# Layer 1's first expert products ahead of its routing, and layer 2's heads with transposed scores

**Profiler page.** How to read it: one execution, slowest core, us unless ns; L and a number is a source line. 1 busy time by engine, 2 the same in 40 slices (tenths; PEclk the granted TensorE clock), 3 DMA queues, 4 the chain that set the end, 5 groups by cost and what they waited for, 6 DMA issues and landing times.

```text
span 569.9 us, 7862 instructions; the slowest of 8 cores (562.3 to 569.9 us)
## 1 busy us (share of the span) xinstructions
PE 483.5 (85%) x2575; PEld 303.3 (53%) x2575; DVE 342.8 (60%) x981; ACT 255.2 (45%) x598; POOL 66.1 (12%) x140
## 2 busy tenths in 40 slices
PE   0988799999999879789999999588999575978966
PEld 0566444443443345435455555356888375866765
DVE  4685665777888625565456522547555367788862
ACT  2376486777777413401101110263344145776772
POOL 1110510111110111210322200110000100000000
PEclk9989999999999868869999999598899686899998
DMA  7910000000000396000211212400233300333100
GB/s 239 254 18 1 0 3 1 2 2 1 2 0 2 120 296 218 21 1 28 56 55 29 71 54 65 180 2 1 84 140 112 110 1 1 109 114 112 56 1 10
DMA packets 15757, 36.63 MB, mean 64 GB/s; under 512 B 4018, under 2 KB 5450, under 8 KB 15332
## 3 DMA queue, kind: packets, MB, share of 16 engines
q1 hardware_dynamic: 15716, 36.12, 19.6%
HBM read 35.93 MB, written 0.13 MB: 63 GB/s over the span
## 4 chain that ended last, share of the span: by engine, by line
PE 46%; DVE 16%; issue 15%; ACT 9%; PEld 5%; DVEq 4%; POOLq 2%; DMA 1%; PEldq 1%; SPq 1%; ACTq 0%; POOL 0%
PE bank L172 40%; PEld bank L172 5%; ACT area L2123 4%; DVE area L2168 3%; PE bank L382 1%; PE bank L1856 1%; PEldq L1121 1%; DVE tops L2147 1%; ACT area L484 1%; PE bank L277 1%; DMA order_pos<-in_order_pos 1%; POOLq L247 1%; ACT xn L262 1%; ACT area L769 1%; ACT area L2131 1%
## 5 line engine op out<-in xcount | busy, mean ns | idle before, releaser
L172 PE MATMUL bank<-area 128*128 128x512 bf16 (+5 forms) x758 | 159.3, 403 | 20.1 <-ACT area L769 5.0
L172 PE MATMUL bank<-xnT,ring 128*128 128x128 f32 (+2 forms) x592 | 136.2, 379 | 1.1 <-issue 0.7
L172 PEld LDWEIGHTS bank<-area 128*128 128x128 f32 (+4 forms) x758 | 71.0, 143 | 85.3 <-issue 20.6
L172 PEld LDWEIGHTS bank<-xnT,ring 128*128 128x128 f32 x592 | 91.0, 205 | 31.8 <-issue 25.5
L172 PE MATMUL bank<-ring,hT 128*128 128x256 f32 x248 | 62.5, 391 | 0.1
L867 DVE TENSOR_REDUCE neg_max<-bank 128x1 f32<-128x512 f32 x64 | 42.0, 687 | 30.3 <-PE bank L172 29.9
L2123 ACT ACTIVATE area<-bank,tau 128x256 f32<-128x256 f32 x96 | 44.2, 480 | 19.4 <-DVE tau L2181 15.4
L172 PEld LDWEIGHTS bank<-ring,hT 128*128 128x128 f32 x248 | 44.8, 190 | 12.1 <-issue 5.1
L869 DVE TENSOR_REDUCE sum_diff<-bank 128x1 f32<-128x511 f32 x64 | 41.4, 684 | 7.4 <-PE bank L172 6.3
L769 ACT ACTIVATE area<-bank,justice 128x512 f32<-128x512 f32 x64 | 44.8, 700 | 0.0
L768 ACT ACTIVATE area<-bank 128x512 f32<-128x512 f32 x64 | 38.7, 605 | 10.7 <-PE bank L172 10.6
(11 more groups left out here) (294 smaller groups left out, 618.2 us busy)
## 6 DMA issues: line engine op xcount, KB each, us to landing
ring<-in_gud SPq DMA_DIRECT2D x66, 384.0 KB, 4.5
area<-in_wqkv SPq DMA_DIRECT2D x2, 768.0 KB
area<-in_decay SPq DMA_DIRECT2D x1, 1024.0 KB
area<-in_wq SPq DMA_DIRECT2D x1, 1024.0 KB, 5.5
area<-in_wo SPq DMA_DIRECT2D x1, 1024.0 KB, 7.6
wo<-in_wo SPq DMA_DIRECT2D x3, 256.0 KB
x<-in_x SPq DMA_DIRECT2D x1, 512.0 KB, 4.2
area<-in_wk SPq DMA_DIRECT2D x1, 512.0 KB
```

Source lines behind the costliest of these rows:

```text
L172: return nc.tensor.matmul(o, l, r, start=start, stop=stop)
```

**Starting point.**

| | before |
|---|---|
| time, median of 2 runs | 568.82 us (568.72 to 568.92) |
| profiled execution | 571.81 us, span of its slowest core 569.9 us |
| TensorE busy, share of the span | 483.5 us, 85% |
| VectorE busy | 342.8 us, 60% |
| ScalarE busy | 255.2 us, 45% |
| 232.7 to 238.5 us (end of layer 1's projections): TensorE busy, granted clock | 2.38 of 5.8 us, 1.00 |
| 238.5 to 246.6 us (barrier to routing): the same | 5.79 of 8.1 us, 0.52 |
| 246.6 to 250 us (first expert product): the same | 3.35 of 3.4 us, 0.50 |
| 366.8 to 386 us (layer 2's projections): the same | 16.92 of 19.2 us, 0.87 |
| 395.6 to 402.5 us (in layer 2's heads): the same | 6.66 of 6.9 us, 0.52 |
| 402.5 to 439.8 us (in layer 2's heads): the same | 36.98 of 37.3 us, 1.00 |
| VectorE's maxima in layer 2's heads | 16 of 691 ns |

**Task.**

```python
# layer 1: linear attention with decay, and 8 experts (top 2) and a shared one
comb = zeros.at[tokens, topk_idx].add(topk_w)          # top 2 of softmax(x @ gate_w)
g = silu(x @ w_gate) * (x @ w_up)                      # for every expert
out = sum(g * comb @ w_down) + silu(x @ sw_gate) * (x @ sw_up) @ sw_down

# layer 2: 16 query heads of 16 wide on 4 key heads, causal softmax, and 8 experts (top 2)
attn = where(causal, -inf, q @ k.T * 16 ** -0.5)
out = softmax(attn) @ v @ wo
gate = minimum(x @ w_gate + b_gate, 7.0)
up = clip(x @ w_up + b_up, -7.0, 7.0)
act = (up + 1.0) * gate * sigmoid(gate * 1.702)
out = sum(scores * (act @ w_down + b_down))            # scores: softmax of the top 2 logits
```

**Modification.** Layer 1: the gate product of unit 0 stands before the turn of the last token tile and its up product behind it, both ahead of the barrier; the gate product of unit 1 stands before the routing's turn. The shift of the logits and their exponential move ahead of the barrier. VectorE does unit 0's gate and up between rank and combination.

Layer 2: the routing's shift, exponential, rank and combination move into the projections. The heads first make the scores of all heads as rows, for their maxima alone. The negated maxima are split in three bf16 parts, turned, copied, and written by three transfers into the first three rows of the queries' pieces (slot 0 of the pieces is now kept free for them, with ones on the keys' side). Then the scores are made again transposed (keys x queries, four heads of one key head at once), with the maximum already in them; their exponential goes to the product with v without a turn. This product has 17 stationary columns and 512 moving ones, and the four key heads write to four groups of output partitions. The sums are copied, turned and divided at the end. The expert units 0 and 1 lie among the rows, the rest among the transposed scores; ScalarE adds the biases of units 0 and 1.

The diff, cut to its core; the lines that it takes out of layer 2's heads are those shown above, and are left out.

```diff
+        BIASED = 2
+        def scalar_bias(act, u, which):
+            s, at = F, F_AT[2]
+            if which == 0:
+                act.wait_ge(s["gate_ready"], at["gate_ready"] + u + 1)
+            if which == 1:
+                wait(act, s["h_ready"], u, at["h_ready"])
+                act.wait_ge(s["up_ready"], at["up_ready"] + u + 1)
+            source, into = ((gate_bank(2), gl[:, u % 2, :]), (up_bank(2), up[:]))[which]
+            for i in range(UNIT):
+                last = act.activation(into[:, i * P:(i + 1) * P], source[:, i * P:(i + 1) * P], ACT.Identity,
+                                      bias=gu_bias[:, u * UNIT + i, which:which + 1])
+            last.then_inc(s["up_taken" if which else "gate_taken"], 1)
         def vector_gate(dve, n, u):
             s, at = F, F_AT[n]
             g = gl[:, u % 2, :]
-            if n == 2:
+            if n == 2 and u < BIASED:
+                dve.wait_ge(s["gate_taken"], at["gate_taken"] + u + 1)
+                dve.tensor_scalar(g, g, 7.0, None, ALU.min).then_inc(s["clipped"], 1)
...
-                bias = gu_bias[:, u * UNIT:(u + 1) * UNIT, 1:2].to_broadcast([P, UNIT, P])
-                dve.tensor_tensor(up[:].rearrange("p (c t) -> p c t", t=P),
-                                  up_bank(n)[:].rearrange("p (c t) -> p c t", t=P), bias, ALU.add)
-                dve.drain().then_inc(s["up_taken"], 1)
+                if u < BIASED:
+                    dve.wait_ge(s["up_taken"], at["up_taken"] + u + 1)
+                else:
+                    bias = gu_bias[:, u * UNIT:(u + 1) * UNIT, 1:2].to_broadcast([P, UNIT, P])
+                    dve.tensor_tensor(up[:].rearrange("p (c t) -> p c t", t=P),
+                                      up_bank(n)[:].rearrange("p (c t) -> p c t", t=P), bias, ALU.add)
+                    dve.drain().then_inc(s["up_taken"], 1)
                 dve.tensor_scalar(up[:], up[:], 7.0, -7.0, ALU.min, ALU.max)
...
+            pe.wait_ge(s["tok_ready"], NT - 1)
+            tensor_gate(pe, 1, 0)
             turn(NT - 1)
+            tensor_up(pe, 1, 0)
...
+            dve.wait_ge(J1["v_copied"], NT)
+            vector_shift(dve, 1, NT)
...
             out_T(NT - 1)
-            scalar_norm_memory(act)
+            scalar_route(act, 1, NT)
...
-            plan = behind["down", -1] + [("route",)]
-            for u in range(UNITS[1]):
+            plan = behind["down", -1] + [("gate", 1), ("route",), ("down", 0)] + behind["down", 0] \
+                + behind["gate", 1] + [("up", 1)] + behind["up", 1] + [("down", 1)] + behind["down", 1]
+            for u in range(2, UNITS[1]):
                 plan += [("gate", u)] + behind["gate", u] + [("up", u)] + behind["up", u] + [("down", u)] + behind["down", u]
...
         def scalar_linear(act):
-            scalar_route(act, 1, NT)
+            scalar_unit(act, 1, 0)
+            scalar_norm_memory(act)
...
         def vector_linear(dve):
-            vector_route(dve, 1, NT)
+            vector_rank(dve, 1, NT)
+            vector_gate(dve, 1, 0)
+            vector_up(dve, 1, 0)
+            vector_combine(dve, 1, NT)
...
             dve.tensor_tensor(logits[:, 0, 0:8], bank[2][:, D:D + 8], rbias[:], ALU.add)
+            vector_shift(dve, 2, 1)
             rotate(dve, q2, bank[2][:, 0:D], tmp[:, 0, 0:D], rope_own[:, 0, :, :], H)
...
             dve.memset(v[:, 0:KVH, :, HD:VW], 1.0)
+            vector_rank(dve, 2, 1)
+            vector_combine(dve, 2, 1)
...
                 scalar_memory(act, c)
+            scalar_route(act, 2, 1)
...
+        A2 = {k: sem(f"heads2_{k}") for k in ("ready", "row_read", "max_split", "turned", "copied", "max_placed",
+                                               "exp_ready", "weighed", "divided")}
+        EXPS2 = 8
+        eT2 = [part("L2", [P, S]) for i in range(EXPS2 - 4)] \
+            + [k.bitcast(F32) for k in (pieces_q2.rearrange("p h a e -> p (h a e)")[:, 0:2 * S],
+                                        pieces_q2.rearrange("p h a e -> p (h a e)")[:, 2 * S:],
+                                        pieces_k2.rearrange("p h t a e -> p (h t a e)")[:, 0:2 * S],
+                                        pieces_k2.rearrange("p h t a e -> p (h t a e)")[:, 2 * S:])]
+        wS2 = part("L2", [P, S])
+        nmp2 = part("L2", [P, 3, H], BF16)
+        nres2 = part("L2", [P, H])
+        nmT2 = part("L2", [P, P], BF16)[0:3 * H]
+        ROWS2, SC2, T2, O2 = (3, 4, 5, 7), (3, 4, 5), 5, 7
+        SHARE = H // KVH
+        UNITS2 = NT * KVH
+        def timetable2():
+            def rows(*hs):
+                return [("row", h) for h in hs]
+            def maxima(*hs):
+                return [("max", h) for h in hs]
+            plan = rows(0, 1) + [("route",)] + rows(2, 3) + maxima(0) + [("place",), ("gate", 0)] + maxima(1, 2, 3)                 + rows(4, 5, 6) + [("use_gate", 0)] + maxima(4, 5) + [("up", 0)] + rows(7, 8, 9)                 + maxima(6, 7, 8) + [("use_up", 0), ("comb", 0)] + rows(10, 11) + [("gate", 1)] + rows(12)                 + maxima(9, 10) + [("use_comb", 0)] + maxima(11) + rows(13, 14) + [("seed",)] + maxima(12) + rows(15)                 + [("down", 0), ("up", 1)] + maxima(13, 14, 15) + [("split_max",), ("use_gate", 1), ("turn_max",),
+                   ("copy_max",), ("comb", 1), ("gate", 2), ("use_up", 1), ("use_comb", 1), ("down", 1)]
+            experts = {1: [("up", 2), ("use_gate", 2)], 3: [("use_up", 2), ("comb", 2), ("use_comb", 2)],
+                       5: [("gate", 3), ("use_gate", 3)], 7: [("down", 2), ("up", 3)],
+                       9: [("use_up", 3), ("comb", 3), ("use_comb", 3)], 13: [("down", 3)]}
+            for n in range(UNITS2):
+                plan += [("score", n)] + experts.get(n, [])
+                if n % KVH == KVH - 2 and n >= KVH:
+                    plan.append(("weigh", n // KVH - 1))
+                plan.append(("exp", n))
+            return plan + [("weigh", NT - 1), ("copy_sums",), ("turn_sums",)]
         def tensor_heads2(pe):
             s = A2
+            for what, *at in timetable2():
+                if what == "row":
+                    h = at[0]
+                    into = bank[ROWS2[h % 4]]
+                    wait(pe, s["row_read"], h - 3)
+                    mm(into[:], qP2[:, h, :], kP2[:, h // SHARE, :], True, False)
+                    mm(into[:], identb[:], causal[:], False, True).then_inc(s["ready"], 1)
+                if what == "turn_max":
+                    pe.wait_ge(s["max_split"], 1)
+                    nc.tensor.transpose(bank[T2][0:3 * H, 0:P // 2].bitcast(BF16), nmp2.rearrange("p a h -> p (a h)"),
+                                        identb[:]).then_inc(s["turned"], 1)
+                if what == "score":
+                    n = at[0]
+                    c, g = n // KVH, n % KVH
+                    into = bank[SC2[n % 3]][:].rearrange("p (h t) -> p h t", t=P)
+                    if n == 0:
+                        pe.wait_ge(s["max_placed"], 3 * 16)
+                    if n == 2:
+                        pe.wait_ge(s["copied"], 1)
+                    wait(pe, s["exp_ready"], n - 2)
+                    mm(into, kP2[:, g, tokens(c)], qP2[:, g * SHARE:(g + 1) * SHARE, :], True, False)
+                    mm(into, identb[:], causal_T[:, c, :].unsqueeze(1).to_broadcast([P, SHARE, P]), False, True
+                       ).then_inc(s["ready"], 1)
+                if what == "weigh":
+                    c = at[0]
+                    pe.wait_ge(s["exp_ready"], KVH * (c + 1))
+                    for g in range(KVH):
+                        last = mm(bank[O2][32 * g:32 * g + VW, :], v[:, g, c, :], eT2[(c * KVH + g) % EXPS2], c == 0,
+                                  c == NT - 1)
+                    last.then_inc(s["weighed"], 1)
+                if what == "turn_sums":
+                    pe.wait_ge(s["copied"], 2)
+                    for g in range(SHARE):
+                        last = nc.tensor.transpose(bank[T2][:, tokens(g)], wS2[:, tokens(g)], ident[:])
+                    last.then_inc(s["turned"], 1)
+                if what == "route":
+                    tensor_route(pe, 2, 1)
+                if what == "seed":
+                    pe.wait_ge(T["placed"], T_AT[2]["placed"] + 1)
+                    tensor_seed(pe, 2)
+                    mm(acc(0), combF[:], dbias[:], False, False)
+                if what == "gate":
+                    tensor_gate(pe, 2, *at)
+                if what == "up":
+                    tensor_up(pe, 2, *at)
+                if what == "comb":
+                    tensor_comb(pe, 2, *at)
+                if what == "down":
+                    tensor_down(pe, 2, *at)
             pe.wait_ge(s["divided"], 1)
             tensor_out_turn(pe, 2, 0)
             tensor_out_product(pe, 2, 0).then_inc(F["summed"], 1)
         def scalar_heads2(act):
             s = A2
+            for what, *at in timetable2():
+                if what == "copy_max":
```

(102 more changed lines are left out.)

**Forecast.** TensorE was taken to set the pace where the change acts, idle only at handovers. 568.8 - 5 (layer 1) - 11.5 (layer 2's heads) + 0.8 (layer 2's projections) = 553 us, range 546 to 561.

**Outcome.** Faster: a run takes 2.0% less time than it did.

The changed kernel takes 558.77 us (median of 11 runs, 557.14 to 563.67). The kernel before has a median of 571.74 us over 10 runs, taken beside it (the two known at first gave 568.82). The ratio is 0.9795, 95% interval 0.9764 to 0.9825: about 11.7 us less. It is faster beyond the noise; whether by more than 2% is not settled, since 0.98 lies in the interval.

The account below looks back on a forecast made before the run.

Parts of the forecast that it names:

- The reason given: Where the change acts, TensorE sets the pace and is idle only at the handovers.
- Layer 2's heads, predicted 11.5 us: Layer 2's heads: TensorE sheds 14.5 us, against 1 us waiting for the maxima and 2 us more at the end.
- the 14.5 us of work that TensorE was to shed: Layer 2's heads: narrow v products and turns replaced by wide products, less the second scores; 14.5 us less TensorE work.
- 21.8 us less: Layer 2's heads: v products (15.5 us) and turns of the exponentials (10.2 us) go, four wide groups cost 3.9 us.
- 7 us more: Layer 2's heads: the second set of scores adds 16 pairs at 0.43 us each, 7 us.
- the 3 us that I had allowed: Layer 2's heads: 1 us waiting for the maxima, 2 us for copying, turning and dividing the sums at the end.
- Layer 1, predicted 5 us: Layer 1's start: three expert products go before the routing turn, into idle or seed-filled time; 5 us less.
- a little less time would be spent at half clock: Layer 1: a little less time at half clock expected, given no size of its own.
- The three products: Layer 1: three expert products put before the routing turn, 5.1 us, in time idle or filled by the seeds.
- 0.4 us net: Layer 1: VectorE's first unit delays the combination about 1.5 us; the earlier shift and exponential give back 1.1.
- Layer 2's projections, predicted 0.8 us longer: Layer 2's projections: 0.5 to 1 us longer by the shift and zeroed slots on VectorE; 0.8 in the sum.
- The strongest way to no gain: Layer 2: VectorE stalls on biases, row transfers exceed 3 us, clock halves for second scores; no layer 2 gain, about 566 us.

Follow-up runs that it names:

- Layer 2's part alone: The kernel before with only layer 2's part of the change; ratio to before 0.9792 (0.9745 to 0.9839), 559.6 us.
- the filled kernel: The changed kernel plus 12 unread products where TensorE would be idle in layer 1; ratio to before 0.9763 (0.9705 to 0.982), 557.16 us.
- layer 1's part alone: The kernel before with only layer 1's part of the change; ratio to before 0.9965 (0.9933 to 0.9997), 568.99 us.

**Why the prediction was right in the total, and off in both terms.**

I had predicted 553 us within 546 to 561; 558.8 us lies in the range, 5.8 us above the forecast. The reason given holds in layer 2, for most of the gain, and fails in layer 1. I had put 0.77 on a gain of over 2%; the ratio of 0.9795 (0.9764 to 0.9825) leaves that open.

**Main cause.** Layer 2's heads became 10.0 us shorter, 61.2 to 51.2 us on every core, mostly because TensorE has less to do in them. Layer 2's part alone gives 0.9792, the whole change 0.9795. The products with v now stream 512 columns past 17 stationary ones, with four key heads side by side on their own output partitions, and cost 4.2 us of busy time instead of 15.5. This form needs the exponentials of four heads with the keys on the partitions, and the transposed scores give them so. The turns of the exponentials are gone, and a second set of scores, about 7 us, took their place, so these two nearly cancel: the gain in work is that of the products with v. When the products with v were made four times over, they took 14.5 us and the heads 61.4 us: the whole gain was gone again. A smaller part is the clock: the old heads were at half clock for 6.8 us on every core, the new ones never. With half of that removed from the old heads by useless products they became no shorter (61.5 us), since TensorE then waited 1.6 us for an exponential. The other half had no such wait behind it. Cores of the old heads whose clock fell twice more, for 3.4 us each, took 64.7 instead of 61.5 us, so that half is worth about 1.6 us of the 10.0 (estimate). ScalarE's biases and the routing that moved out of the heads were not tried apart.

The Trainium skill, in TensorE: Matmul & The Clock Gate, section "Why this matters for your kernels", says that small products whose outputs lie at partitions 32j land in separate column groups of the array and run side by side. The trace agrees: the four products of a group start within 0.02 us of one another, in layer 0 and in the new heads, and a group of four costs 0.85 to 0.99 us.

**Layer 2's heads, predicted 11.5 us, measured 10.0.** The step that was mis-sized is the 14.5 us of work that TensorE was to shed. (The terms before it, 21.8 us less and 7 us more, give 14.8.) It shed 11.6 us of busy time, and that includes what the old heads lost to half clock, 2 to 3 us by the estimate that follows. I had added up the lengths of the v products and turns (15.5 and 10.2 us), but their instructions overlap the next ones and some had run at half clock; by the starts at full clock, a turn costs 0.43 to 0.53 us, about 7 us in all, and a head's products with v 0.81 to 0.91 us, about 13.5 us. Less the 4 us of the new products and the 7 us of the second scores, that is 9 to 10 us of work. Against that the losses were smaller than the 3 us that I had allowed: idle time grew by 1.6 us. The maxima's transfers cost nothing. One wait of 1.8 us came for unit 1, whose biases ScalarE adds behind its copy of the maxima, and the end of the heads is no longer than it was (from the last products with v to the sum 5.4 us, 427.01 to 432.37; before 5.9 us, 439.66 to 445.58).

**Layer 1, predicted 5 us, measured 1.6.** The step that failed is that a little less time would be spent at half clock. The three products did move ahead of the routing, but much of the time that this freed went back to the clock. On six of eight cores TensorE was at half clock for about 13.6 us behind the barrier, as long as before (on the other two for 10.3 and 6.8 us), and now more of this lies over work that the stream waits for. The gate product of unit 1 took 3.75 instead of 1.88 us, and the routing's turn waited 1.3 us for it though VectorE was done. Before, 7.9 of the 13.6 us (core 5) had lain over seeds, scores and the time in which TensorE waited for the routing anyway.

A second term was put at nothing: with the expert products gone from behind the routing, TensorE waits there for VectorE three times (0.54, 0.48 and 0.47 us on core 5), 1.5 us that were hidden before. For core 5 this nearly closes the account, as an estimate: 5.6 us of products moved (three of 1.88; I had put 1.7 for one, and the same row, 5.43 us for six instructions at half clock, gives 1.8), less 1.6 us by which the routing's turn comes later behind the first seed (9.29 against 7.69 us), less 1.5 us of waits, less 0.7 us more at half clock behind the turn, leaves 1.8 us; that core gained 1.2 us. VectorE's first unit, for which I had counted 0.4 us net, delayed the routing by 0.3 us.

With TensorE's idle time filled with useless products, the stretch from barrier to sum fell from 115.6 to 113.0 us, so the clock's part is shown by a run. On the one core whose clock never fell it took 111.7 us, 5.4 us less than before the change. That looks like the 5 us that I had counted, and is so by luck: the kernel before loses 2.7 us to half clock behind the routing (two expert products took 6.23 us by the starts there, and 3.53 us at full clock in the filled kernel), so about half of the 5.4 us is the clock's, and half is the move's (estimate).

What had the engine done before the clock fell? On core 5 TensorE was busy for 4.79 of the 5.0 us up to the fall: turns, an expert product, then seeds with one stationary row and the first scores, with 64. In the filled kernel the clock fell at about the same place on seven cores. So it fell there with next to no idle time in the 5 us ahead of it; why is open. The filler kept the stretch that followed short, 3.4 us. The Trainium skill, in TensorE: Matmul & The Clock Gate, section "What's actually happening", says that the moment of a change of the clock depends on where a free-running counter happens to be. The cores are in line with it: the same program had one stretch at half clock on some and two on others, with 2.7 us between them.

**Layer 2's projections, predicted 0.8 us longer, measured 0.5.** Compared between cores that were at half clock equally long there (13.7 us), they took 28.2 us before, 28.5 us with layer 2's part alone and 28.7 us in the changed kernel. The direction is right and the term somewhat too large: part of the shift fell into time in which VectorE waits for TensorE's keys (1.58 us idle before, 1.07 us now, on core 5). TensorE's wait for the queries' pieces grew from 1.25 to 1.53 us. The medians of layer 2's part alone (28.12 against 28.16 us before) hide this, since more of its cores were at half clock for only 10.2 us.

**The strongest way to no gain,** that the maxima become a serial phase with a slow transfer and a fallen clock, did not come: the transfers (1.8 us) lay behind expert work, and the clock was 1.00 in the heads on all cores. One part of it did, in a small way: VectorE stood idle for 2.5 us for ScalarE's biases, which cost TensorE its wait of 1.8 us.

**What to carry to other kernels.**

A product with few stationary columns is worth turning round so that the wide side streams and several of them stand side by side on separate output partitions, if what it needs beside that (here a second set of scores) costs less than it saves; count such work by the starts of the instructions, not by their lengths. Moving work into idle time ahead of a wait gives back little if the clock falls all the same: look at the clock over the moved work, and where TensorE must wait with important work behind it, a few useless full-size products in the gap can cost less than they bring. And less time at half clock was worth nothing where the engine then only waited for the next one. Compare cores that were at half clock equally long before you call a stretch changed or unchanged.

**What was not expected of the hardware.**

- Filler of 2.6 us on TensorE made layer 1's stretch 2.5 us shorter, as told above.
- Layer 2's old heads, 61.2 to 61.5 us on nearly all cores, took 64.3 us on core 1 in the run with layer 1's part alone, and 64.7 us on three cores with filled idle time. The clock of these cores fell twice more there, for 3.4 us each, with TensorE busy all the while: 19.79 of 20 us from 420 to 440 us at a clock of 0.86 in the first. Why is open; the new heads never showed it.
- The last part of the kernel (layer 3), which no run touched, took 122.8 to 124.3 us in the median of a run's cores. It goes with the clock: cores that were at half clock for 3.4 us about 114 us behind the heads' sum took 123.8 to 124.4 us, and those that were not took 122.3 to 123.5 us, over all 56 cores of the seven executions. The first kind were seven of eight cores before, four in the changed kernel, all eight with layer 2's part alone and none with layer 1's part alone. So the 0.8 us of the change's gain that stand there are the clock's and not the work's, and nothing shows that the change brings them. Two cores of the kernel before, one of either kind:

```profile
559.10:563.10 4.00, 3.92 (x20) 3.69 (x20) 0.35 (x1) 2.08 (x5) 0.00 (x0) 0.57 0.01 4
560.90:564.90 4.00, 2.33 (x11) 1.71 (x9) 0.42 (x1) 0.00 (x0) 0.00 (x0) 1.00 0.05 16
```

- A small VectorE operation, 128x68 elements, took 1.05 us before the change, beside a GpSimd operation of 1.04 us that started 0.08 us ahead of it, and 0.23 us after the change, with none beside it. In the changed kernel another one of 32 columns, 0.18 us before, took 0.88 us beside the same GpSimd operation.
